# A graph layer with its second edge layer in 32-column parts, x added early, and its branches swapped

### What is the reference?

```python
h1 = h @ aw_W + aw_b
C = 0.5 * (jnp.cos(edge_weight * (PI / CUTOFF)) + 1.0)
Wf = ssp(ssp(edge_attr @ m1_W + m1_b) @ m2_W + m2_b)
Wf = Wf * C[:, None]
msg = h1[src] * Wf
agg = jax.ops.segment_sum(msg, dst, num_segments=n_nodes)
out = ssp(agg @ o1_W + o1_b) @ o2_W + o2_b
...
x = _layernorm(x + out)
```

### Which lines change?

Each `m2` matmul of 128 columns of weights becomes four of 32. x is loaded in the prologue in three parts, and VectorE adds the bias of the last layer to it there, instead of GpSimd behind the last gather. GpSimd copies the indices of four groups at once. The last group's work on VectorE is put in another order, and in ScalarE, TensorE and VectorE the branch that runs comes second.

```diff
-        idx_now = sb("idx_now", [P, 4, TILES], I32)
+        idx_now = sb("idx_now", [P, 2, UNROLL * TILES], I32)
...
+            x_v = x.rearrange("(t p) f -> p t f", p=P)
+            for i in range(3):
+                a, b = X_CUTS[i], X_CUTS[i + 1]
+                sp.dma_start(z[:, a:b, :], x_v[:, a:b, :]).then_inc(x_loaded[i], 16)
...
-            sp.dma_start(z[:, :, :], x.rearrange("(t p) f -> p t f", p=P)).then_inc(x_loaded, 16)
...
-                pool.wait_ge(idx_ready, g + 1)
-                if not last:
-                    copy_indices(g + 1, (k + 1) % 4)
+                if k % UNROLL == 0:
+                    pool.wait_ge(idx_ready, n + 1)
+                if k % UNROLL == 2 and not last:
+                    for i in range(UNROLL):
+                        if positive(n):
+                            pool.wait_ge(gathered[i], n * (16 * TILES))
+                    copy_indices(n + 1, 1 - k // UNROLL)
...
-            for t in range(NTILES):
-                last = pool.tensor_tensor(z[:, t, :], z[:, t, :], o2_bias[:, :], ALU.add)
-            last.then_inc(xb_ready, 1)
...
-            with act.If(widest_span < WIN):
-                edges(True)
-            with act.Else():
-                edges(False)
+            with act.If(widest_span > WIN - 1):
+                edges(False)
+            with act.Else():
+                edges(True)
...
-                            last = nc.tensor.matmul(u2[b][:, h, j * F:(j + 1) * F], a1[:, b, e0:e0 + P],
-                                                    m2_sb[:, kf, :], start=False, stop=(kf == KF - 1),
-                                                    skip_group_check=True)
+                            for c in range(0, P, TWIN):
+                                last = nc.tensor.matmul(u2[b][c:c + TWIN, h, j * F:(j + 1) * F],
+                                                        a1[:, b, e0 + c:e0 + c + TWIN], m2_sb[:, kf, :], start=False,
+                                                        stop=(kf == KF - 1), skip_group_check=True)
...
+            def residual(i):
+                a, b = X_CUTS[i], X_CUTS[i + 1]
+                dve.wait_ge(x_loaded[i], 16)
+                nc.vector.tensor_tensor(z[:, a:b, :], z[:, a:b, :],
+                                        o2_bias[:, :].unsqueeze(1).to_broadcast([P, b - a, F]), ALU.add)\
+                  .then_inc(xb_ready, 1)
+
+            between = {6: square_cosine, H1_BEFORE_M1: lambda: residual(0),
+                       H1_BEFORE_M1 + 1: lambda: (clamp1(0, 0), residual(1)), H1_BEFORE_M1 + 2: lambda: act1(0, 0)}
...
+            residual(2)
...
                 if fits:
                     match_own(g, k)
+                clamp2(g, k, 0)
+                first = window_start(g - 3)
+                clamp2(g, k, 1)
+                if fits:
                     place_own(g, k)
                     weigh_own(g, k)
-                    add_own(left[0], win_sum[left[0] % 2], start[0])
-                for half in range(2):
-                    clamp2(g, k, half)
...
```

More of the change, by code:

```diff
@@ L163, in gnn_resnorm_kernel @@
         xT_loaded = [sem(f"xT_loaded{i}") for i in range(4)]
-        x_loaded = sem("x_loaded")
+        X_CUTS = [0, 8, 12, NTILES]
+        x_loaded = [sem(f"x_loaded{i}") for i in range(3)]
         att_loaded = [sem(f"att_loaded{i}") for i in range(2)]
@@ L317, in _ @@
             pool.wait_ge(edge_loaded, 48)
[L319 to L329, removed]
-                pool.wait_ge(idx_ready, g + 1)
-                if not last:
-                    copy_indices(g + 1, (k + 1) % 4)
-                for j in range(TILES):
-                    pool.indirect_dma_start(msg[:, k, j * F:(j + 1) * F], None, h1_table,
-                                            bass.IndirectOffsetOnAxis(idx_now[:, k, j:j + 1], 0))\
-                        .then_inc(gathered[k], 16)
@@ L338, in _ @@
-            copy_indices(0, 0)
[L339 to L349, removed]
-            for t in range(NTILES):
-                last = pool.tensor_tensor(z[:, t, :], z[:, t, :], o2_bias[:, :], ALU.add)
@@ L352, in _, with copy_indices, gather @@
-            last.then_inc(xb_ready, 1)
+            BLOCK = UNROLL * TILES
+            def copy_indices(n, c):
+                pool.tensor_copy(idx_now[:, c, :], src_sb[:, bass.ds(n * BLOCK, BLOCK)]).then_inc(idx_ready, 1)
+            def gather(g, k, n, last=False):
+                if k % UNROLL == 0:
[5 more added lines that the diff above has]
+                    copy_indices(n + 1, 1 - k // UNROLL)
+                read = g - 3 if isinstance(g, int) else nc.snap(g - 3)
+                pool.wait_ge(h1_stored, 16 * UNITS)
+                if positive(read):
+                    pool.wait_ge(msg_read, read)
+                for j in range(TILES):
+                    i = k % UNROLL * TILES + j
+                    pool.indirect_dma_start(msg[:, k % UNROLL, j * F:(j + 1) * F], None, h1_table,
+                                            bass.IndirectOffsetOnAxis(idx_now[:, k // UNROLL, i:i + 1], 0))\
+                        .then_inc(gathered[k % UNROLL], 16)
@@ L354, in _ @@
+            turn = 2 * UNROLL
+            assert NG % turn == 0
+            copy_indices(0, 0)
+            for k in range(turn):
+                gather(k, k, k // UNROLL)
+            with pool.Fori(1, NG // turn - 1) as q:
+                for k in range(turn):
+                    gather(q * turn + k, k, q * 2 + k // UNROLL)
+            for k in range(turn):
+                gather(NG - turn + k, k, NG // UNROLL - 2 + k // UNROLL, last=(k >= UNROLL))
         @block.scalar
@@ L654, in edges @@
                     step(s, s % UNROLL, fits, s // UNROLL)
-            with pe.If(widest_span < WIN):
+            with pe.If(widest_span > WIN - 1):
+                edges(False)
+            with pe.Else():
                 edges(True)
-            with pe.Else():
-                edges(False)
             def o1(c):
@@ L764, in act1 @@
                                                op0=ALU.add, op1=ALU.max).then_inc(a1_ready, 1)
-            between = {6: square_cosine, H1_BEFORE_M1 + 1: lambda: clamp1(0, 0), H1_BEFORE_M1 + 2: lambda: act1(0, 0)}
+            def residual(i):
[6 more added lines that the diff above has]
+                       H1_BEFORE_M1 + 1: lambda: (clamp1(0, 0), residual(1)), H1_BEFORE_M1 + 2: lambda: act1(0, 0)}
             dve.wait_ge(bias_loaded, 64)
@@ L886, in last_messages, with window_start @@
                 g, k = NG - 1, (NG - 1) % UNROLL
-                left = range(g - 3 if fits else g - 1, g + 1)
-                start = [dve.value_load(base_i[0:1, n:n + 1], min_val=0, max_val=N) for n in left] if fits else []
+                def window_start(n):
+                    return dve.value_load(base_i[0:1, n:n + 1], min_val=0, max_val=N) if fits else None
                 if fits:
                     match_own(g, k)
+                clamp2(g, k, 0)
+                first = window_start(g - 3)
+                clamp2(g, k, 1)
+                if fits:
                     place_own(g, k)
                     weigh_own(g, k)
-                    add_own(left[0], win_sum[left[0] % 2], start[0])
-                for half in range(2):
-                    clamp2(g, k, half)
[L896 to L900, removed]
+                    add_own(g - 3, win_sum[(g - 3) % 2], first)
+                filt(g, k, 0)
+                starts = [window_start(g - 2)]
+                message(g, k, g // UNROLL, 0)
+                starts.append(window_start(g - 1))
+                filt(g, k, 1)
+                starts.append(window_start(g))
+                message(g, k, g // UNROLL, 1)
+                for i, n in enumerate((g - 2, g - 1, g)):
+                    if fits:
+                        add_own(n, win_sum[n % 2], starts[i])
+                    elif i > 0:
                         add_all(n, n % UNROLL)
-                    elif i > 0:
-                        add_own(n, win_sum[n % 2], start[i])
             dve.wait_ge(cut_ready, 1)
@@ L918, in edges @@
                 last_messages(fits)
-            with dve.If(widest_span < WIN):
+            with dve.If(widest_span > WIN - 1):
+                edges(False)
+            with dve.Else():
                 edges(True)
-            with dve.Else():
-                edges(False)
             steps = [0]
@@ L987, in _ @@
                 if c == 1:
-                    dve.wait_ge(xb_ready, 1)
+                    dve.wait_ge(xb_ready, 3)
                 if 1 <= c <= CHUNKS:
```

### Where does the old version spend its time?

The page is one execution under the profiler, slowest core; times in us unless marked ns, Lnnn a source line. Parts: engine busy times, 40 slices in busy tenths (PEclk is TensorE's granted clock), DMA queues, the critical chain, the costliest instruction groups (busy, mean ns, idle before and its releaser), DMA issues.

```text
span 688.1 us, 16158 instructions
## 1 busy us (share of the span) xinstructions
PE 651.3 (95%) x5264; PEld 490.0 (71%) x5264; DVE 623.8 (91%) x1095; ACT 594.6 (86%) x691; POOL 489.7 (71%) x554
## 2 busy tenths in 40 slices
PE   6989988999999999999999999999999999976992
PEld 5867766777777777777777777777777777753671
DVE  4569978999999999999999999999999999992785
ACT  2179978999999999999999999999999999961574
POOL 3068888878788878787888787878887878888000
PEclk9999998999999999999999999999999999996998
DMA  8643375434434343343434343443434343320022
GB/s 265 224 125 111 121 249 185 130 111 125 122 111 125 113 123 114 123 121 115 126 110 128 108 129 110 125 124 111 126 111 125 111 125 119 103 77 3 24 68 96
DMA packets 40759, 83.82 MB, mean 122 GB/s; under 512 B 8228, under 2 KB 19647, under 8 KB 40743
## 3 DMA queue, kind: packets, MB, share of 16 engines
q0 software_dynamic: 19968, 54.55, 26.0%
q1 hardware_dynamic: 20775, 29.07, 13.7%
HBM read 77.11 MB, written 6.48 MB: 121 GB/s over the span
## 4 chain that ended last, share of the span: by engine, by line
PE 87%; DVE 5%; ACT 3%; DMA 2%; issue 2%; DVEq 1%; POOL 0%; ACTq 0%; SPq 0%; POOLq 0%
PE psum L542 52%; PE psum L528 16%; PE psum L557 8%; PE psum L570 3%; PE psum L668 3%; PE psum L512 3%; PE psum L680 2%; DMA msg<-h_table,idx_now 1%; DMA xT_sb<-in_xT 1%; ACT e L375 1%; DVE msg L798 1%; DVE e L790 1%; DVE e L781 1%; DVE a L946 0%; DVE stats L961 0%
## 5 line engine op out<-in xcount | busy, mean ns | idle before, releaser
L334 POOL DMA_INDIRECT msg<-h_table,idx_now x416 | 441.7, 1062 | 112.2 <-issue 108.7
L542 PE MATMUL psum<-m_sb,a 128*128 128x256 f32 x1664 | 388.2, 386 | 1.4 <-ACT psum L389 1.2
L542 PEld LDWEIGHTS psum<-m_sb,a 128*128 128x128 f32 x1664 | 308.5, 190 | 50.3 <-issue 2.6
L798 DVE TENSOR_TENSOR msg<-e,msg 128x1024 f32<-128x1024 f32 (+1 forms) x105 | 127.4, 1214 | 5.3 <-DMA msg<-h_table,idx_now 5.0
L396 ACT ACTIVATE e<-e,half_one 128x1024 f32<-128x1024 f32 (+1 forms) x105 | 119.4, 1137 | 9.3 <-DVE e L781 9.2
L762 DVE SCALAR_TENSOR_TENSOR a<-psum,e 128x1024 f32<-128x1024 f32 x104 | 126.1, 1213 | 1.3 <-ACT e L375 1.2
L790 DVE SCALAR_TENSOR_TENSOR e<-psum,e 128x1024 f32<-128x1024 f32 (+1 forms) x105 | 126.7, 1206 | 0.6 <-ACT e L396 0.5
L375 ACT ACTIVATE e<-e,half_one 128x1024 f32<-128x1024 f32 x104 | 118.1, 1136 | 5.6 <-DVE e L754 5.6
L528 PE MATMUL psum<-att,m_sb 64*128 64x256 f32 x832 | 118.6, 404 | 4.0 <-ACT tiles_sb L404 4.0
L389 ACT ACTIVATE psum<-m_bias 128x1024 f32<-128x1024 f32 x104 | 106.8, 1028 | 14.5 <-PE psum L642 3.5
L370 ACT ACTIVATE e<-psum 128x1024 f32<-128x1024 f32 x104 | 106.5, 1024 | 14.1 <-PE psum L528 11.9
(11 more groups left out here) (71 smaller groups left out, 336.9 us busy)
## 6 DMA issues: line engine op xcount, KB each, us to landing
att<-in_attrT SPq DMA_DIRECT2D x52, 256.0 KB, 2.8
msg<-h_table,idx_now POOLq DMA_INDIRECT x416
z<-in_x SPq DMA_DIRECT2D x1, 3200.0 KB, 16.0
h_table<-h_sb SPq DMA_DIRECT2D x12, 256.0 KB, 3.0
out<-z SPq DMA_DIRECT2D x5, 512.0 KB
xT_sb<-in_xT SPq DMA_DIRECT2D x1, 1152.0 KB, 10.0
xT_sb<-in_xT SPq DMA_DIRECT2D x2, 512.0 KB, 6.6
xT_sb<-in_xT SPq DMA_DIRECT2D x1, 1024.0 KB, 8.0
```

Of the source, the lines that this page charges most:

```text
L334: pool.indirect_dma_start(msg[:, k, j * F:(j + 1) * F], None, h1_table, bass.IndirectOffsetOnAxis(idx_now[:, k, j:j + 1], 0))\
L542: last = nc.tensor.matmul(u2[b][:, h, j * F:(j + 1) * F], a1[:, b, e0:e0 + P], m2_sb[:, kf, :], start=False, stop=(kf == KF - 1), skip_gro ...
L798: nc.vector.tensor_tensor(rows, part(e2[:, k % 2, :], half), rows, ALU.mult).then_inc(msg_ready, 1)
```

### How fast was the old version?

| | before |
|---|---|
| median of 3 runs | 689.49 us (688.67 to 693.09) |
| profiled execution | 689.88 us, span 688.1 us |
| TensorE matmul busy | 651.3 us (95%) |
| VectorE busy | 623.8 us (91%) |
| ScalarE busy | 594.6 us (86%) |
| GpSimd busy | 489.7 us (71%) |
| chain that ended last | PE 87%, DVE 5%, ACT 3%, DMA 2%, issue 2% |
| second layer's matmuls (L542) | 52% of the chain, 388.2 us busy, 1664 instructions |

### Did it help?

New time over old: 1.0109, so slower.

The changed kernel takes 698.50 us (median of 4 runs) where the kernel before takes 689.61 us: a ratio of 1.0109, with a 95% interval of 1.0072 to 1.0146. It is slower, by 1.1%. The span of the profiled execution grew by 10.3 us, from 688.1 to 698.4 us.

A forecast was written before the change was run, and what follows sets the result against it. The prediction took TensorE to set the loop's pace at 5.51 us a group, with VectorE right behind. From 689.5 us it took 6 for the loop and 6 for its end, added 3 for the prologue: about 680 us, range 670 to 693.

The forecast's parts named there:

- the loop's gain: Loop over 104 groups: a shorter second layer on TensorE saves about 6 us, the most that VectorE's floor allows.
- VectorE's floor of 5.45 us a group: Loop: VectorE, busy 198.08 of 200 us, cannot go below 5.51 x 0.99 = 5.45 us a group.
- The narrow matmuls side by side: Second layer on TensorE: four 32-column parts run side by side, streamed columns unchanged, saving some tenths of a microsecond a group.
- the danger named: Second layer: a group's 64 narrow matmuls run partly one after another, 4.0 instead of 3.65 us, giving about 720 us.
- The end of the loop: After the last gathers: moving the bias addition, clamping first and putting the used branch last give back about 6 us.
- The prologue: Before the loop: loading x before the node table's store, VectorE's addition and the jump at entry cost an estimated 3 us.

### Why was the prediction wrong?

The main cause of the slowdown is the faster second layer. It let TensorE's group shrink below what the gathers on GpSimd can follow, and the loop fell from 5.51 us a group, set by TensorE, to 5.63 us, set by the gathers. (A group is 512 edges with four gathers of 128 rows, a message is VectorE's product with these rows, and the lead is the time from the end of a group's last gather to its message.) With the second layer alone put back into matmuls of 128 columns, the changed kernel took 687.8 us instead of 698.5; with the narrow second layer alone, the kernel before took 700.8 us instead of 690.1; and with idle matmuls that slow the changed kernel's TensorE to 5.53 us a group, it took 690.2 us.

**The step that failed** is the loop's gain: that VectorE's floor of 5.45 us a group was the next limit, and that the loop would so win some 6 us "whatever TensorE gains". It lost instead: from the first gather to the last group's message it took 10.8 us longer (592.5 against 581.7). VectorE's floor did turn out lower, at 5.37 us, where nothing holds it up, so on that account the loop could have won more than was forecast. But GpSimd was left out of the sum. The page gave it 71% busy, which looks like slack, but in the loop the rest is a fixed pause of 0.30 us between gathers: in the kernel before, four gathers (4.24 us), the copy of the indices and the pauses already filled the whole 5.51 us, of which 0.44 us were stretch of the gathers. Whether four gathers fit depends on when VectorE's two clamps (each a `tensor_scalar` of 0.69 us) fall. In the changed kernel a gather beside no clamp takes 0.95 us (at most 0.97); one across both takes 1.5 us on average and up to 2.57. At a pace of 5.51 us, the gathers of one group of the kernel before take 0.98, 1.06, 1.25 and 0.95 us. At 5.37 us, one gather comes to lie across both clamps, three gathers take the whole group, and GpSimd loses its lead in nine groups. After that the messages wait for rows: 25.0 us in all, against 5.0.

The Trainium skill, on the page "SBUF — State Buffer", section "Who interferes with whom", says that VectorE's `tensor_scalar` can enter a mode in which it holds a port pair that it shares with GpSimd, and that the later of the two then stands still until the other's instruction ends; the section "SBUF: two separate sides" says that this also keeps GpSimd from preparing its DMAs. The traces agree in part. Both clamps are such instructions, and in the changed kernel the gathers grow only beside them (0.95 us beside none, 1.51 us beside two). But it is the gather that grows also where it began first: one begun at 306.79 us takes 1.87 us, and the clamps begun after it keep their 0.69. And a gather need not lose a clamp's whole length: in the kernel before, the one that takes 1.06 us at 307.37 us has a whole clamp of 0.68 us inside it. That the port is what they share was not measured here by itself. With both clamps cut to 8 columns (the rest left unclamped), the mean gather fell from 1.110 to 1.016 us and the kernel took 661.7 us.

**The narrow matmuls side by side**: right. From the second layer's first load to the next first-layer load it takes 3.65 us both before and after, the latter with a short wait in it; the passage from placement to the second layer fell from 0.55 to 0.38 us, and the danger named, narrow matmuls that run partly one after another so that the second layer takes 4.0 us, did not come. The kernel became slower for another reason than the one given.

**The end of the loop**, forecast at 6 us: right in sign, with about half of the size. From the last group's message to the end of the span the changed kernel takes 65.1 us instead of 68.3 (3.2 us less). With the second layer put back, so that the gathers lead in both kernels, the stretch from the message two groups earlier to the end takes 74.6 us instead of 78.7 (4.2 less). The half-width clamps fell from 1.61 to 0.95 us, and the pause before the output layer from 3.03 to 0.59 us; no run tried the parts of the change to the end one by one.

**The prologue**, forecast at 3 us: the first gather came 2.7 us later, and in a loop that the gathers set this is what counts. The number is right in part by luck, though: the forecast had TensorE set the pace, and TensorE's first second-layer matmul came 5.6 us later (43.53 instead of 37.92 us). Moving the load of x also had an effect that nobody would read from its length. In the kernel before, the load inside the loop makes one message wait 4.0 us while GpSimd goes on issuing; that wait is where its lead of 6.2 us comes from. Moved to the prologue by itself, the load cost the kernel before 6 us (697.1 against 690.8). In the changed kernel it decides nothing: loaded once more inside the loop, x gave a lead of 5.3 us, which was gone five groups later (700.4 us).

What stays open: why the phase with one gather across both clamps holds the gathers at 5.37 us and not at 5.51. Between the two clamps VectorE leaves 0.11 us after and 0.26 us before, which fits, but no run changed that alone. Nor is it shown what keeps a lead constant. From 150 to 550 us GpSimd hardly rests in any run, with a lead or without (no pause above 0.31 us, or 0.61 with the narrow clamps), so where the lead stays the same, the gathers with their stretch, the pauses and the index copies fill the pace exactly; how they settle there was not tried. The index copies for four groups were not tried by themselves; with and without them the narrow second layer gives groups of 5.6 us.

### What carries over to other kernels?

An engine that is 71% busy can still be full: look at its timeline for pauses of one fixed length, and add them to its work, and ask how much of its busy time is stretch. Before a stage on the bounding engine is shortened, work out what the next limits are at the new pace, GpSimd's DMA issue among them, and see how long its gathers get when they meet VectorE's clamps. Where two engines disturb one another, the lead that one has over the other sets the time: measure it (from the last gather of a group to the use of its rows), remember that a change of it moves time between the loop and its end, see where it is won and lost, and don't take a transfer out of a loop without looking at what it delays.

### What did the runs show that was not expected?

- The loop has two lasting modes. At the pace of the wide second layer it runs at 5.51 us a group with the gathers 3.5 or 6.2 us ahead, or at 5.61 us with none ahead (1.9 us, the landing alone). One wait of 4.0 us moved the kernel before from one to the other.
- Adding matmuls of zeros to each group, in front of a stage of the bounding engine, took a kernel from 698.5 to 690.2 us.
- With the branch that runs put last, TensorE's pause before the output layer fell from 3.03 to 0.59 us, while its first second-layer matmul came 5.6 us later (43.53 instead of 37.92 us, after a pause of 4.73 us in which it waited for nothing that the profile shows). That the branch moved the pause from the end to the start fits this, but no run changed the order of the branches alone. The late start didn't cost the kernel its full length: the gathers, which set the loop, began 2.7 us later.
- Short `tensor_scalar` instructions go with longer gathers too: with both clamps cut to 8 columns (0.17 us each) the gathers beside no `tensor_scalar` took 0.95 us, those beside one or more 1.09 us. From 150 to 550 us, no gather of any run that overlaps none takes more than 0.98 us.
- A gather of 128 rows takes GpSimd 0.95 us and a fixed 0.30 us pause, as long as no clamp of VectorE lies beside it: at most 0.97 us for the 258 of the changed kernel that overlap none, such as one of 0.94 us at 305.55 us beside the 1.22 us product of a message.
